# Output projections laid between a pair's logits and weighted values, x1 loaded pair by pair, outputs stored one by one, first loads on two queues

### Which function is being tuned?

```python
x = x + _L0_ffn_ref(_L0_cond_ref(cond_2048, cond_2048, x, coupling, bias), w1, w2)   # this sum is x1
x = x + _L1_ffn_ref(_L1_cond_ref(x, cond_2048[:, None, :], W_emb, b_emb, g_norm, W_qkv, g_q, g_k, W_out), weight, bias)

# in _L1_cond_ref, for each batch row and head
logits = jnp.einsum('bhqd,bhkd->bhqk', q, k) * d ** (-0.5)
attn = jax.nn.softmax(logits, axis=-1)
o = jnp.einsum('bhqk,bhkd->bhqd', attn, v)
return o + o @ W_out
# in _L1_ffn_ref
xs = jnp.maximum(jnp.max(jnp.abs(x).astype(jnp.float32)), EPS)     # over the whole tensor
ws = jnp.maximum(jnp.max(jnp.abs(weight).astype(jnp.float32)), EPS)
y = jnp.einsum('bsk,nk->bsn', x_q, w_q) * (xs * ws)
return y.astype(jnp.bfloat16) + bias
```

### What does the change do?

The first loads are given out by two engines, and the copy of `cond` for `p` is not loaded a second time. The first time step's drive is made by itself. In each pair from the third on, one output projection stands between the logits and the weighted values and one behind these; VectorE adds the first one's residual ahead of normalizing. In the last pair the second projection stands behind the transposed outputs, and the filling product there goes; five filling products at the end of the recurrence become two. x1 is loaded a pair at a time, once the pair's logits are made, into the room of its queries; outputs go where the keys stood and are stored tile by tile. The largest magnitude needs one product on TensorE in place of two. (The renamings of the buffers are left out below.)

```diff
@@ sync engine: first loads @@
-            sp.dma_start(p_raw[:, :], by_groups(cond)).then_inc(S["ld_p"], 16)
-            sp.dma_start(bias_N[:, :], bias...).then_inc(S["ld_bias"], 16)
+            for j in range(J):
+                sp.dma_start(W_c[B * j:B * j + B, :, :],
+                             coupling_T[NJ * j:NJ * j + NJ, :].rearrange("(c m) n -> m c n", m=B)
+                             ).then_inc(S["ld_coupling"], 16)
...
-                    if isinstance(n, int) and n == 0:
-                        sp.dma_start(W_c[B * j:B * j + B, :, :], ...).then_inc(S["ld_coupling"], 16)
-            load_drive(0)
@@ scalar engine: first loads @@
+            act.dma_start(bias_N[:, :], bias...).then_inc(S["ld_bias"], 16)
+            for j in range(J):
+                act.dma_start(drive_raw[B * j:B * j + B, :, :], x[:, 0:TS, NJ * j:NJ * j + NJ]
+                              ).then_inc(S["drive_loaded"], 16)
@@ gpsimd @@
-            nc.gpsimd.tensor_tensor(drive[:, :, :], drive_raw[:, :, :], ...).then_inc(S["drive_ready"], 1)
+            nc.gpsimd.tensor_tensor(drive[:, 0, :], drive_raw[:, 0, :], bias_N[:, :], ALU.add
+                                    ).then_inc(S["first_drive"], 1)
+            nc.gpsimd.tensor_tensor(drive[:, 1:TS, :], drive_raw[:, 1:TS, :], ...).then_inc(S["drive_ready"], 1)
@@ sync engine: x1 and outputs @@
-            sp.wait_ge(S["logits_ready"], PAIRS)
-            for part in range(2):
-                tiles = slice(part * PAIRS // 2, (part + 1) * PAIRS // 2)
-                sp.dma_start(x1_all[:, tiles, :], x1_rows[tiles, :, :].rearrange("a p n -> p a n")
-                             ).then_inc(S["x1_loaded"], 16)
-            with sp.Fori(0, PAIRS // 2) as i:
-                hold(sp, ("f_done", i * 2 + 2))
-                sp.dma_start(out_rows[bass.ds(i * 2, 2), :, :].rearrange("a p n -> p a n"),
-                             x1_all[:, bass.ds(i * 2, 2), :]).then_inc(S["stored"], 16)
+            def load_x1(a, a1):
+                hold(sp, ("logits_ready", a1))
+                sp.dma_start(x1_at[:, :, bass.ds(a, 1), :],
+                             x1_rows[bass.ds(a, 1), :, :].rearrange("a p (c w) -> p c a w", w=P)
+                             ).then_inc(S["x1_loaded"], 16)
             with sp.Fori(0, PAIRS // 2 - 1) as i:
                 for m in range(2):
                     hold(sp, ("v_ones_ready", i * 2 + (m + 1)))
                     load_v(sp, i * 2 + (m + 2), m)
+                    load_x1(i * 2 + m, i * 2 + (m + 1))
+            for a in range(PAIRS - 2, PAIRS):
+                load_x1(a, a + 1)
+            with sp.Fori(0, PAIRS) as i:
+                hold(sp, ("f_done", i + 1))
+                sp.dma_start(out_rows[bass.ds(i, 1), :, :].rearrange("a p n -> p a n"),
+                             out_at[:, bass.ds(i, 1), :]).then_inc(S["stored"], 16)
@@ vector engine: a pair @@
-                    normalize(i * 2 + k)
+                    if kind == BLOCKS - 1 and k == 1:
+                        normalize(i * 2 + k)
+                        residual(i - 1, 2 * k, 4)
+                    else:
+                        if kind > 0:
+                            residual(i - 1, 2 * k, 4)
+                        normalize(i * 2 + k)
                     if kind > 0:
-                        for j in range(2):
-                            residual(i - 1, 2 * k + j, 4 + j)
+                        residual(i - 1, 2 * k + 1, 5)
@@ vector engine: largest magnitude @@
             dve.wait_ge(S["ymax_ps"], 1)
-            nc.vector.tensor_reduce(top[:, 1:2], PS[0:1, 0, 0:P], AX, ALU.max).then_inc(S["ymax_step"], 1)
-            dve.wait_ge(S["ymax_ps"], 2)
-            nc.vector.tensor_scalar(y_max, PS[:, 1, 0:1], 1e-6, None, ALU.max).then_inc(S["y_factor"], 1)
+            nc.vector.tensor_reduce(y_max, PS[:, 0, 0:P], AX, ALU.max).then_inc(S["ymax_step"], 1)
+            dve.wait_ge(S["ymax_step"], BLOCKS * KC + 2)
+            nc.vector.tensor_scalar(y_max, y_max, 1e-6, None, ALU.max).then_inc(S["y_factor"], 1)
@@ vector engine: outputs @@
-                    tile = x1_all[:, bass.ds(i * 4 + m, 1), :].rearrange("p a n -> p (a n)")
-                    nc.vector.tensor_tensor(tile, y_b[m], tile, ALU.add).then_inc(S["f_done"], 1)
+                    nc.vector.tensor_tensor(
+                        out_at[:, bass.ds(i * 4 + m, 1), :].rearrange("p a (c w) -> p (a c) w", w=P),
+                        y_b[m].rearrange("p (c w) -> p c w", w=P),
+                        x1_at[:, :, bass.ds(i * 4 + m, 1), :].rearrange("p c a w -> p c (a w)"), ALU.add
+                        ).then_inc(S["f_done"], 1)
@@ tensor engine @@
                     if kind == G + 2 and s == 13:
-                        for _ in range(5):
+                        for _ in range(2):
                             mm(PS[:, 1, :], ident[:, :], W_o[:, 0, :], True, True)
...
-            def out_projection(blk, c, bank):
+            def out_projection(blk, c, bank, a):
                 wait(pe, "oT_done", 2 * blk + 2)
+                wait(pe, "PT_ready", a * 2 + 2)
...
                 transposed_exponentials(a)
                 if a < PAIRS - 1:
                     logits(a + 1)
-                weighted(a)
-                if a < 2:
-                    keep_clock(2)
+                    if a >= 2:
+                        out_projection(a // 2 - 1, 2 * (a % 2), 4, a)
+                    weighted(a)
+                    if a >= 2:
+                        out_projection(a // 2 - 1, 2 * (a % 2) + 1, 5, a)
+                    else:
+                        keep_clock(2)
+                    transposed_outputs(a)
                 else:
-                    for j in range(2):
-                        out_projection(a // 2 - 1, 2 * (a % 2) + j, 4 + j)
-                transposed_outputs(a)
-            keep_clock(1, bank=2)
+                    weighted(a)
+                    out_projection(a // 2 - 1, 2 * (a % 2), 4, a)
+                    transposed_outputs(a)
+                    out_projection(a // 2 - 1, 2 * (a % 2) + 1, 5, a)
...
-            mm(PS[0:1, 0, 0:P], y_max, ident[:, :], True, True).then_inc(S["ymax_ps"], 1)
-            pe.wait_ge(S["ymax_step"], BLOCKS * KC + 2)
-            mm(PS[:, 1, 0:1], ones[0:1, :], top[:, 1:2], True, True).then_inc(S["ymax_ps"], 1)
+            mm(PS[:, 0, 0:P], y_max.broadcast_to([P, P]), ident[:, :], True, True).then_inc(S["ymax_ps"], 1)
```

More of the change, by code:

```diff
@@ L172, in reservoir_ffn_attention_kernel @@
         o_n = qk_n
-        y_q8 = big[:, 0:2048].bitcast(f8).rearrange("p (c t) -> p c t", c=KC)
-        x1_all = big[:, 4096:4096 + PAIRS * N].rearrange("p (a n) -> p a n", n=N)
-        y_b = [big[:, 2048 + 256 * m:2304 + 256 * m].bitcast(bf16) for m in range(4)]
+        y_q8 = at_rest[:, 1024:3072].bitcast(f8).rearrange("p (c t) -> p c t", c=KC)
+        y_b = [at_rest[:, 256 * m:256 * m + 256].bitcast(bf16) for m in range(4)]
+        x1_at = big[:, 0:8192].rearrange("p (c a w) -> p c a w", c=KC, w=P)
+        out_at = big[:, 8192:16384].rearrange("p (a n) -> p a n", n=N)
         row_max, row_recip = sb("row_max", [P, HEADS]), sb("row_recip", [P, 2, HEADS // 2])
@@ L187, in reservoir_ffn_attention_kernel @@
         ps_qkv = [PS[:, 5, :], PS[:, 6, :], PS[:, 7, :]]
-        names = """ld_coupling ld_state ld_p ld_bias ld_w1 ld_w2 ld_emb ld_cond ld_bemb ld_gnorm ld_wqkv ld_gains
+        names = """ld_coupling ld_state ld_bias ld_w1 ld_w2 ld_emb ld_cond ld_bemb ld_gnorm ld_wqkv ld_gains
             ld_wout ld_wf ld_bf drive_loaded x_loaded q_gathered x1_stored v_stored
@@ L192, in reservoir_ffn_attention_kernel @@
             w_rounded w_ready wf_step wf_ps bias_shifted gains_ready
-            drive_ready square_ready cubic_ready rest_ready state_ready qT_ready tanh_ready ic_ready q_clipped
+            first_drive drive_ready square_ready cubic_ready rest_ready state_ready qT_ready tanh_ready ic_ready q_clipped
             p_rawed p_ready v1_ready v2_ready lin2_ready lin3_ready lin4_ready
@@ L293, in _ @@
             sp.dma_start(q_ring[:, TS - 1, :], by_groups(cond)).then_inc(S["ld_state"], 16)
-            sp.dma_start(p_raw[:, :], by_groups(cond)).then_inc(S["ld_p"], 16)
-            sp.dma_start(bias_N[:, :], bias.rearrange("(j n) -> j n", j=J).unsqueeze(1).broadcast_to([J, B, NJ])
-                         ).then_inc(S["ld_bias"], 16)
+            for j in range(J):
+                sp.dma_start(W_c[B * j:B * j + B, :, :],
+                             coupling_T[NJ * j:NJ * j + NJ, :].rearrange("(c m) n -> m c n", m=B)
+                             ).then_inc(S["ld_coupling"], 16)
             def load_drive(n):
-                if not (isinstance(n, int) and n == 0):
-                    hold(sp, ("drive_ready", n))
+                hold(sp, ("drive_ready", n))
                 for j in range(J):
@@ L304, in load_drive @@
                                  x[:, bass.ds(n * TS, TS), NJ * j:NJ * j + NJ]).then_inc(S["drive_loaded"], 16)
```

(47 more changed lines are left out.)

### What did one profiled run look like?

How to read it: one execution, slowest core, us unless ns; L and a number is a source line. 1 busy time by engine, 2 the same in 40 slices (tenths; PEclk the granted TensorE clock), 3 DMA queues, 4 the chain that set the end, 5 groups by cost and what they waited for, 6 DMA issues and landing times.

```text
span 839.3 us, 47834 instructions
## 1 busy us (share of the span) xinstructions
PE 789.5 (94%) x18732; PEld 572.7 (68%) x18732; DVE 675.8 (81%) x2767; ACT 493.7 (59%) x1350; POOL 263.9 (31%) x434
## 2 busy tenths in 40 slices
PE   4978799999999999999999999999999988999996
PEld 2545467777777777777778777777764557877762
DVE  2889888999999999999989999999953257767557
ACT  1688665667676666667667666767666232222215
POOL 1002224344425334443534434352544510000000
PEclk9999999999999999999999999999999999999899
DMA  5944011111111111111111111111121121110145
GB/s 174 352 160 158 20 38 36 25 47 36 48 24 48 38 33 45 38 41 29 50 36 34 47 29 45 35 49 31 29 85 40 39 75 35 36 40 27 39 164 201
DMA packets 51380, 53.62 MB, mean 64 GB/s; under 512 B 10508, under 2 KB 36108, under 8 KB 50700
## 3 DMA queue, kind: packets, MB, share of 16 engines
q1 hardware_dynamic: 51212, 51.03, 20.1%
HBM read 34.21 MB, written 12.58 MB: 56 GB/s over the span
## 4 chain that ended last, share of the span: by engine, by line
PE 81%; DVE 7%; DMA 4%; issue 3%; ACT 2%; SPq 2%; DVEq 0%; POOL 0%; POOLq 0%; ACTq 0%
PE PS L1131 73%; DMA big<-in_w_T 3%; PE PS L1276 2%; PE PS L1330 2%; PE PS L1226 2%; PE PS L1247 1%; PE PS L1355 1%; DMA W_c<-in_coupling_T 1%; ACT wo L535 1%; DVE big L774 1%; DMA x_tok<-in_x 1%; DVE big L1120 1%; DVE big L1112 1%; DVE z L926 0%; DVE row_max L1040 0%
## 5 line engine op out<-in xcount | busy, mean ns | idle before, releaser
L1131 PE MATMUL PS<-W_c,tanhT 128*32 128x128 f32 x8192 | 274.3, 275 | 23.7 <-DMA W_c<-in_coupling_T 12.5
L1131 PEld LDWEIGHTS PS<-W_c,tanhT 128*32 128x32 f32 x8192 | 222.3, 110 | 50.7 <-ACT tanhT L694 31.1
L1131 PE MATMUL PS<-W_x,arena 128*32 128x256 f32 (+1 forms) x3088 | 210.4, 381 | 1.5 <-ACT arena L617 1.4
L694 ACT ACTIVATE tanhT<-qT 128x64 f32<-128x64 f32 x510 | 102.2, 247 | 169.4 <-DVE qT L932 167.3
L1131 PEld LDWEIGHTS PS<-W_x,arena 128*32 128x32 f32 (+1 forms) x3088 | 97.7, 110 | 43.8 <-issue 2.5
L449 POOL TENSOR_TENSOR small<-small,minus_half 128x16 f32<-128x16 f32 x32 | 96.8, 3026 | 3.6 <-POOL small L445 2.0
L932 DVE STREAM_TRANSPOSE qT<-z 128x64 f32<-128x64 f32 x384 | 69.7, 219 | 0.0
L1131 PE MATMUL PS<-wo,r1T 128*32 128x512 bf16 x1024 | 67.2, 379 | 1.1 <-DVE x L958 0.7
L1131 PE MATMUL PS<-wo,W_c 128*128 128x256 f32 x256 | 67.3, 422 | 0.3 <-issue 0.3
L1131 PE MATMUL PS<-wo,arena 128*32 128x512 bf16 x1024 | 66.7, 379 | 0.0
L878 DVE SCALAR_TENSOR_TENSOR cubic<-sq,z 128x128 f32<-128x128 f32 x192 | 54.5, 284 | 12.4 <-ACT sq L528 12.2
(11 more groups left out here) (150 smaller groups left out, 1377.1 us busy)
## 6 DMA issues: line engine op xcount, KB each, us to landing
big<-in_w_T SPq DMA_DIRECT2D x2, 4096.0 KB, 18.1
arena<-in_x SPq DMA_DIRECT2D x64, 64.0 KB, 2.0
q_tok<-q_ring SPq DMA_DIRECT2D x256, 16.0 KB, 1.8
x_tok<-in_x SPq DMA_DIRECT2D x64, 64.0 KB, 2.0
x_dram<-x SPq DMA_DIRECT2D x64, 64.0 KB, 1.7
v_dram<-v_tok SPq DMA_DIRECT2D x64, 64.0 KB, 1.6
W_x<-v_dram SPq DMA_DIRECT2D x64, 64.0 KB, 2.2
big<-x_dram SPq DMA_DIRECT2D x2, 2048.0 KB, 11.9
```

What stands on the lines that cost most here:

```text
L694: nc.scalar.activation(tanhT[:, half(i)], qT[:, half(i)], ACT.Tanh, scale=(IN_SCALE[1:] + [1.0])[stage]).then_inc(S["tanh_ready"], 1)
L1131: return nc.tensor.matmul(o, a, b, start=start, stop=stop)
```

### How long did it take before?

| what | value |
|---|---|
| median of 3 runs | 838.77 us (837.62 to 840.17) |
| profiled execution, own time | 841.3 us |
| its span | 839.3 us |
| mean granted TensorE clock | 0.989 of full speed |
| PE, DVE, ACT, POOL busy | 94%, 81%, 59%, 31% of the span |
| chain of waits, share by engine | PE 81%, DVE 7%, DMA 4%, issue 3%, ACT 2% |
| bytes read, written | 34.21 MB, 12.58 MB |

### What was predicted before the run?

TensorE was taken to set the pace in the attention over pairs. The terms, 12 + 2 + 1.6 + 0.9 + 1 - 1.4 = 16.1 us less, gave 822.5 us, between 814 and 832.

### What happened to the run time?

Faster: a run takes 1.6% less time than it did.

The changed kernel takes 826.62 us in the median of four runs (824.85 to 827.24), against 839.47 us for the kernel before (837.62 to 840.29 in its four runs on the same chip). The ratio is 0.9837, with a 95% interval of 0.9809 to 0.9864: 12.85 us less. The forecast was 822.5 us, with a range of 814 to 832.

The account below looks back on a forecast made before the run.

Parts of the forecast that it names:

- Gaps and slow clock: In the attention over pairs, long products between the short runs let instruction supply catch up: about 12 of 16.7 us lost.
- First loads: At the start, issuing the coupling's load sooner on another queue brings PE's start at 12.49 us about 2 us forward.
- Three filling products less: After the recurrence, dropping three filling products wins perhaps 1.6 us before the normalized keys become the limit.
- The last pair's filling product: After the last pair, dropping one filling product gives 0.9 us.
- one round trip less with a smaller last store: At the end, one round trip less for the maximum and a last store of half the size give about 1 us.
- VectorE's additional work ahead of normalizing: Per pair, VectorE's residual ahead of normalizing leaves TensorE no slack before the transposed outputs: costs 0.1 us, 1.4 us over 14.

### Why was the prediction right, and where it missed?

**The main cause.** The kernel became 12.85 us faster because TensorE hardly runs out of instructions any more in the attention over pairs. Before, a pair's 64 logit products and 64 weighted-value products stood back to back, and in five of the sixteen pairs TensorE stood idle for 0.3 to 2.0 us, 7.8 us in all, with no data missing; behind four of those gaps the granted clock fell, 0.72 to 0.84 in the mean of the pair, which is partly 1.2 in place of 2.4 GHz. Of the 17.4 us that the pairs lost against undisturbed ones, 7.8 us were the gaps, 9.0 us the slower work in the four pairs with the lower clock, and 0.6 us smaller delays. With one output projection (eight matmuls of the trace) between the two runs the gaps sum to 0.9 us and the granted clock is 1.00 in every pair. The stretch from the logits of pair 1 to those of pair 15 fell from 112.40 to 99.48 us. That order alone, put into the kernel before, gave 829.2 us against 840.3, 11.1 us less.

**That it is the supply of instructions, and the spacing that helps.** Eight additional matmuls of the same shape as an output projection, laid between the logits and the weighted values, left no gap (851.2 us); laid behind both, they left 8.9 us of gaps (861.3 us). With 32 instructions put ahead of the pairs of the kernel before, the gaps moved by exactly 16 products, which are 32 instructions (the places behind 38, 46 and 54 of 64 weighted values became 22, 30 and 38), and the gaps summed to 9.8 us. The places give the size of a block as well. In the kernel before, a gap comes 8 products (16 instructions) later after four pairs, so five blocks are four pairs and 16 instructions; and from the gap behind 54 to the one behind 24 in the next pair, one block is a pair less 60 instructions. Both hold together only for a block of 256 and a pair of 316 instructions, of which the trace counts 312 as matmuls and loads. The kernel with eight more matmuls behind the weighted values has 332 in a pair, and its five gaps, behind 60, 36, 50, 64 and 26 weighted values, fit that to the product. A gap thus falls where a block of 256 instructions ends, if the end comes inside the weighted values or behind them.

The queue that brings the instructions shows the same. In the changed kernel, the kernel before and the five variants of them that had gaps, every one of the 24 gaps ended 2.2 to 2.9 us after one packet on that queue; for the gap that ended at 772.80 us in the kernel before, the window from 770.1 to 770.2 us holds it:

```profile
q8 instruction: 1, 0.02, 80.5%
```

The Trainium skill, page "Runtime: NRT & Kernel Launch", section "Instruction fetch mechanics", says that instructions come in blocks of 16 KiB, 256 instructions, while the block before is executed. The traces agree: the instruction queue of the kernel before moved 148 packets and 2.42 MB, 16 KB each (`q8 instruction: 148, 2.42, 1.2%`), and the gaps keep the step of 256. The section also says that the cost of crossing a block is mostly hidden; here it was up to 2.2 us in short products, and the measurement decides. When a block is asked for isn't settled, nor why ends in the logits or early in the weighted values mostly left no gap: behind 22 of them there was one in the kernel with 32 more instructions, and none in the kernel with more products behind.

**The share of the order isn't one number.** With the order alone undone in the changed kernel, it took only 4.7 us more (831.3 us), with three gaps of 4.9 us in sum and one fall of the clock. The rest of the change removes twelve instructions ahead of the pairs and puts two more waits into each, so blocks end in other places: behind 42, 46 and 50 weighted values, with none at 24. Seen from the kernel before, the same order was worth 11.1 us. The two effects overlap. The new order left little of the gaps in each of three kernels whose blocks end in different places (0.9, 0.6 and 0.8 us in sum); with the old order they summed to 4.9, 7.8, 8.9 and 9.8 us in four.

Point by point:

- *Gaps and slow clock, 12 us of 16.7 won.* The mechanism was right. By the traces the loss beyond undisturbed pairs fell from 17.4 to 2.0 us, 15.4 us. That is the pair of profiled executions; the one of before was 1.8 us above its median, the one of after 1.8 us below, and the clock doesn't fall behind every gap: the kernel before took 836.3 us in an execution with a mean granted clock of 0.996, and 843.6 us in one with 0.984.
- *First loads, 2 us.* This step failed. It took the coupling's arrival for the limit: "issuing it sooner ... should bring that about 2 us forward". The coupling came 1.04 us sooner (first product at 11.45 in place of 12.49 us), but the drive landed as late as before: GpSimd could begin on it at 11.71 us (11.65 before). VectorE's first two sums then took 1.19 us beside GpSimd's second addition, 0.49 us before, and the first new state came at 14.51 in place of 14.56 us. TensorE's second round of products still began 1.0 us sooner, and the first time step ended 1.25 us sooner (21.90 in place of 23.15 us). The second step took that back. ScalarE converts the weights loaded from `w_T` between two tanh; it waited 1.62 us for them to land and began at 28.97 us, where before it began at 28.57 us without a wait, and TensorE waited 1.41 us for the tanh. In five traces with the old loads the second step ended at 32.3 to 33.0 us, in three with the new ones at 32.5 to 33.0 us, and in seven of the eight ScalarE waited for those weights there, 0.3 to 2.2 us. Nothing of the 2 us can be seen behind it.
- *Three filling products less, 1.6 us.* From the first filling product to the logits of pair 0 it was 4.23 in place of 5.86 us, 1.63 us less, and the wait there is now for the normalized keys, 0.7 us, as foreseen.
- *The last pair's filling product, 0.9 us, and one round trip less with a smaller last store, 1 us.* Measured: 1.26 us from the last logits to the rounding, of which the maximum is 0.52 us, and 0.27 us for the store. That makes 1.5 of the 1.9 us.
- *VectorE's additional work ahead of normalizing, -1.4 us.* The term was mis-sized and its reason was wrong. An ordinary pair is 0.22 us longer, 2.6 us in twelve, and TensorE never waits for the transposed outputs' data there. It is TensorE's own time: the 16 projection products take 3.73 in place of 3.56 us when they are split around the short ones, and the logits ahead of them 0.87 in place of 0.83 us. The same 0.2 us stood between the kernels with eight more matmuls between the short runs and behind them (8.85 and 8.65 us a pair).

The sum of 16.1 us (838.77 less that is 822.7 us, put down as 822.5) against 12.85 measured: the lost 2 us of the start and the longer pair account for 3.2 us, and the end for 0.4; the gaps by the profiled traces would have given 3.4 us more than forecast, which the medians don't show. In the pair of traces the misses offset each other, 16.3 us won against 16.1 forecast; that is luck, since what the gaps give back depends on how often the clock fell.

### What carries over to other kernels?

Where an engine idles for "issue" inside a run of very short instructions, look whether the gap moves by a fixed count of products from one repetition to the next, and whether a packet of the instruction queue comes a fixed time ahead of its end: here that marked the end of an instruction block, and not a data wait. Lay longer instructions between the short runs rather than behind them; in this kernel that cost 0.2 us a pair and took away the gaps and the falls of the clock together. Taking or adding a few instructions elsewhere moved such gaps here and changed what the same order was worth from 4.7 to 11.1 us, so a variant should be tried at more than one position before its share is believed. A load that lands sooner helps only up to the next load that the same chain waits for, here the weights that came at 28.97 us.

### What did the hardware show that was not expected?

- The position of a gap could be forecast to the product: with 32 more instructions ahead of the pairs, gaps came behind 22, 30, 38, 52 and 60 of 64 weighted values, as forecast. A sixth, behind four projection products, and the absence of one behind 8 were not.
- From one packet on the instruction queue to TensorE's next instruction it was 2.2 to 2.9 us in all 24 gaps.
- The granted clock fell behind some gaps and not others. In the kernel before with 32 more instructions ahead of the pairs it fell to 0.84 in the mean of the pair behind 2.00 and 1.91 us, and stayed at 1.00 behind 1.82, 1.66 and 1.59 us. With the order undone in the changed kernel it was 0.83 behind 1.46 us and 1.00 behind 1.75 us. (In the kernel with more products behind the weighted values it was 0.86 in a pair with a gap of 1.59 us.) Among pairs with a gap of 1.4 to 2.0 us in the first two of these kernels and the kernel before, those where it fell to 0.83 or 0.84 were 10.2 to 10.8 us long, and those at full clock 8.8 to 9.0 us.
- Sixteen matmuls of four columns with full loads of weights took 1.9 and 2.1 us, and the stretches behind them ran at granted clocks of 0.76 and 0.62.
- Loads of x1 pair by pair doubled the DMA share in a pair (0.28 in place of 0.13) and left its length as it was.
